# Four graph layers on one chip: order of norms, turns and columns at the join of layers 1 and 2

**Profiler page.** The page is one execution under the profiler, slowest core; times in us unless marked ns, Lnnn a source line. Parts: engine busy times, 40 slices in busy tenths (PEclk is TensorE's granted clock), DMA queues, the critical chain, the costliest instruction groups (busy, mean ns, idle before and its releaser), DMA issues.

```text
span 123.8 us, 2852 instructions; the slowest of 8 cores (122.2 to 123.8 us)
## 1 busy us (share of the span) xinstructions
PE 114.8 (93%) x1017; PEld 90.3 (73%) x1017; DVE 99.5 (80%) x293; ACT 79.7 (64%) x155; POOL 54.1 (44%) x87
## 2 busy tenths in 40 slices
PE   4999999998999998999996999999999999999990
PEld 4987365533665597979996699999973443999990
DVE  0478888899798898885789679999867797899982
ACT  4038467986865667799946559920395778979530
POOL 2169964999999974440278100006760000000040
PEclk9999999999999999999999999999999999999999
DMA  2760899999999989995000000000000000000014
GB/s 55 183 208 0 125 115 153 161 158 154 236 139 166 199 168 190 136 196 107 3 5 0 0 0 0 0 5 0 0 0 8 0 0 0 0 5 0 8 54 124
DMA packets 24881, 9.47 MB, mean 76 GB/s; under 512 B 21408, under 2 KB 23584, under 8 KB 24864
## 3 DMA queue, kind: packets, MB, share of 16 engines
q1 hardware_dynamic: 23296, 6.95, 32.7%
q0 software_dynamic: 1152, 2.10, 11.8%
q10 hardware_dynamic: 416, 0.20, 0.6%
HBM read 5.57 MB, written 0.52 MB: 49 GB/s over the span
## 4 chain that ended last, share of the span: by engine, by line
PE 45%; DVE 17%; DMA 15%; ACT 9%; POOL 6%; issue 5%; SPq 0%; DVEq 0%; ACTq 0%
DMA pT<-src_lo 6%; DMA code<-in_adj 5%; DMA xs<-in_x 4%; DVE weighed_late L1819 4%; PE turned L1186 4%; PE scores L1039 3%; PE scores L1186 3%; PE scores L1042 3%; PE out_ps L1186 2%; POOL rstd L759 2%; DVE z L1819 2%; ACT hn L1341 2%; POOL src_lo L802 2%; PE scores L1204 1%; DVE stats L1607 1%
## 5 line engine op out<-in xcount | busy, mean ns | idle before, releaser
L1341 ACT ACTIVATE hn<-xs,norm_bias,rstd 128x128 f32<-128x128 f32 x22 | 9.3, 484 | 14.3 <-POOL norm_bias L769 13.2
L802 POOL TENSOR_TENSOR src_lo<-probs,src_hi 128x1024 f16<-128x1024 f32 x6 | 12.8, 2131 | 0.5
L759 POOL TENSOR_TENSOR rstd<-mean_var,minus_half 128x4 f32<-128x4 f32 (+2 forms) x12 | 10.1, 841 | 6.5 <-DVE mean_var L1611 6.5
L872 POOL TENSOR_TENSOR xs<-xs,upd 128x256 f32<-128x256 f32 x2 | 1.5, 750 | 25.4 <-ACT upd L1462 25.4
L1490 ACT ACTIVATE probs<-z,exp_bias 128x1024 f32<-128x1024 f32 x8 | 9.2, 1152 | 4.1 <-DVE exp_bias L1546 2.9
L893 PE MATMUL out_ps<-ident 128*128 128x128 f32 x54 | 9.5, 356 | 1.6 <-POOL ident L749 1.6
L1404 ACT ACTIVATE src_lo<-scores 128x512 f32<-128x512 f32 x12 | 7.0, 592 | 5.2 <-DVE scores L1738 5.2
L893 PEld LDWEIGHTS out_ps<-ident 128*128 128x128 f32 x54 | 9.1, 268 | 1.6 <-POOL ident L749 1.6
L1480 ACT ACTIVATE squares<-code,minus_half 128x1024 bf16<-128x1024 f16 x8 | 9.3, 1163 | 0.6
L1607 DVE BATCH_NORM_STATS2 stats<-xs 128x6 f32<-128x128 f32 x22 | 5.1, 283 | 5.5 <-DMA xs<-in_x 5.1
L1738 DVE COPY_PREDICATED scores<-code,scores 128x512 f32<-128x512 int16 x12 | 8.2, 690 | 1.4 <-DMA code<-in_adj 0.8
(11 more groups left out here) (326 smaller groups left out, 374.2 us busy)
## 6 DMA issues: line engine op xcount, KB each, us to landing
code<-in_adj POOLq DMA_DIRECT2D x8, 256.0 KB, 11.3
xs<-in_x SPq DMA_DIRECT2D x2, 256.0 KB, 4.4
w_later<-in_later SPq DMA_DIRECT2D x1, 384.0 KB, 6.3
w_early<-in_early SPq DMA_DIRECT2D x1, 256.0 KB, 5.8
out_x<-xs SPq DMA_DIRECT2D x2, 128.0 KB, 2.1
w_early<-in_early SPq DMA_DIRECT2D x1, 195.5 KB, 5.9
codeT<-code SPq DMA_TRANSPOSE x8, 3.4
out_x<-xs ACTq DMA_DIRECT2D x1, 128.0 KB, 2.2
```

The lines of the kernel that those rows point to most:

```text
L759: ins = nc.gpsimd.tensor_tensor(rstd[:, b:e], mean_var[:, b:e, 1], minus_half[:, b:e], ALU.pow)
L802: nc.gpsimd.tensor_tensor(lo, probs[:, t % 2, :], hi, ALU.subtract).then_inc(crossed_lo, 1)
L1341: ins = nc.scalar.activation(hn[:, r, :], xs[:, r, :], ACT.Relu, scale=rstd[:, r:r + 1], bias=norm_bias[:, r:r + 1])
```

**Old kernel.**

| what | before |
|---|---|
| time, median of 3 (lowest to highest) | 125.39 us (124.94 to 125.66) |
| time of the profiled execution | 125.65 us |
| its span on the slowest core, core 1 | 123.8 us (cores 122.2 to 123.8) |
| mean granted TensorE clock of the cores | 0.996 to 1.0 |
| busy: TensorE, VectorE, ScalarE, GpSimd | 114.8, 99.5, 79.7, 54.1 us |
| chain that ended last: TensorE, VectorE, ScalarE, GpSimd | 45%, 17%, 9%, 6% |
| dummy products at the join, 12 (24 passes) | 64.01 to 66.91 us |

**Task.**

```python
h = jnp.maximum(_layernorm(x), 0.0); x = x + layer0(h, adj)
h = jnp.maximum(_layernorm(x), 0.0)
x = x + leaky_relu(h @ B + mean_over_neighbours(h) @ W, 0.1)      # layer 1
h = jnp.maximum(_layernorm(x), 0.0)
Wh = h @ W2; s_i = Wh @ a_src; s_j = Wh @ a_dst                   # layer 2
e = leaky_relu(s_i[:, None] + s_j[None, :], 0.2); e = where(adj == 0, -inf, e)
x = x + softmax(e) @ Wh
h = jnp.maximum(_layernorm(x), 0.0); x = x + layer3(h, adj)
```

**Patch.** Tiles 4 to 7 of layer 2 are normalised by VectorE in one operation from mean and `rstd`, without a bias and without the separate centring; the norm of tiles 0 to 3 stays on ScalarE and is signalled by pairs. GpSimd makes the bias of tiles 0 to 3 ahead of the addition `own` of tiles 6 and 7. The statistics of tiles 6 and 7 come ahead of the norm of 4 and 5. The low half and the columns of tiles 0 to 3 come ahead of the norm and the turn of tiles 6 and 7, and three and two dummy products stand between the turns.

```diff
-CENTRED = ((1, 7, 8), (2, 6, 8), (3, 6, 8))
-ON_DVE = ((1, 7, 8), (2, 6, 8), (3, 6, 8))
+CENTRED = ((1, 7, 8), (3, 6, 8))
+ON_DVE = ((1, 7, 8), (2, 4, 6), (2, 6, 8), (3, 6, 8))
+BY_PAIRS = ((1, 0, 4), (2, 0, 4))
...
+UNBIASED = ((2, 4, 6), (2, 6, 8))
...
-    if (layer, b, e) == (1, 0, 4):
-        return [("norm", 1, 0, 2, "act"), ("norm", 1, 2, 4, "act")]
+    if (layer, b, e) in BY_PAIRS:
+        return [("norm", layer, b, b + 2, "act"), ("norm", layer, b + 2, e, "act")]
...
-    order += [("degree", 6, 8), ("mean", 6, 8), ("leaky", 4, 6), ("own", 6, 8), ("shift_norm", 2) + g0]
+    order += [("degree", 6, 8), ("mean", 6, 8), ("leaky", 4, 6), ("shift_norm", 2) + g0, ("own", 6, 8)]
     order += [("x_add", 4, 6, "dve")]
     order += [("stats", 2) + g1, ("rstd", 2) + g1, ("leaky", 6, 8), ("x_add", 6, 8, "dve")]
-    order += norm(2, *g0) + [("fill",) + t0] + norm(2, *g1) + [("fill",) + t1]
-    order += [("stats", 2) + g2, ("rstd", 2) + g2]
-    order += norm(2, *g2) + [("empty",) + t0, ("fill",) + t2]
+    order += norm(2, *g0) + [("fill",) + t0, ("warm", 3, (2,) + g1, OUT), ("stats", 2) + g2, ("rstd", 2) + g2] + norm(2, *g1) + [("fill",) + t1]
+    order += [("empty",) + t0] + ([] if all_types else [("fill", "columns", 2) + g0 + (0,), ("warm", 2, (2,) + g1, OUT)])
+    order += norm(2, *g2) + [("fill",) + t2]
...
-    order = [("fill",) + r0, ("fill",) + c0, ("empty",) + t[0], ("empty",) + t[1], ("fill",) + c1, ("fill",) + c2]
+    order = [("fill",) + r0, ("empty",) + t[0], ("empty",) + t[1], ("fill",) + c1, ("fill",) + c2]
...
-                            if ev[1:] not in CENTRED + NEGATED_BY_DVE:
+                            if ev[1:] not in CENTRED + UNBIASED + NEGATED_BY_DVE:
                                 nc.gpsimd.tensor_scalar(minus_mean[:, b:e], mean_var[:, b:e, 0], -1.0, None, ALU.mult
                                                         ).then_inc(rstd_step, 1)
                             ins = nc.gpsimd.tensor_tensor(rstd[:, b:e], mean_var[:, b:e, 1], minus_half[:, b:e], ALU.pow)
-                            if ev[1:] in CENTRED:
+                            if ev[1:] in CENTRED + UNBIASED:
                                 ins.then_inc(rstd_done, 1)
                                 continue
...
-                            if layer == DIRECT_LAYER:
+                            direct = layer == 0 or rstds[rstd_of(layer, b, e) - 1] in UNBIASED
...
-                                if layer == DIRECT_LAYER:
+                                if direct:
                                     ins = nc.vector.tensor_scalar(hn[:, r, :], xs[:, r, :], mean_var[:, r, 0:1],
                                                                   rstd[:, r:r + 1], ALU.subtract, ALU.mult)
```

More of the change, by code:

```diff
@@ L65 @@
 PAIRS = tuple((b, b + 2) for b in range(0, R, 2))
-CENTRED = ((1, 7, 8), (2, 6, 8), (3, 6, 8))
-ON_DVE = ((1, 7, 8), (2, 6, 8), (3, 6, 8))
+CENTRED = ((1, 7, 8), (3, 6, 8))
+ON_DVE = ((1, 7, 8), (2, 4, 6), (2, 6, 8), (3, 6, 8))
+BY_PAIRS = ((1, 0, 4), (2, 0, 4))
 SHIFTED_LATER = ((2, 0, 4),)
 NEGATED_BY_DVE = ((0, 0, 4), (0, 4, 8), (2, 0, 4))
-DIRECT_LAYER = 0
+UNBIASED = ((2, 4, 6), (2, 6, 8))
 EARLY_ROWS = 4
@@ L602, in rstd_steps @@
             def rstd_steps(k):
-                return sum(0 if st in CENTRED else 1 if st in NEGATED_BY_DVE else 2 for st in rstds[:k + 1])
+                return sum(0 if st in CENTRED + UNBIASED else 1 if st in NEGATED_BY_DVE else 2 for st in rstds[:k + 1])
             def negations(k):
@@ L1334, in _ @@
                             if is_centred(layer, b):
-                                act.wait_ge(centred, layer)
+                                act.wait_ge(centred, len([st for st in CENTRED if st[0] <= layer]))
                             for r in range(b, e):
@@ L1626, in _ @@
                             _, layer, b, e, _ = ev
-                            if layer == DIRECT_LAYER:
+                            direct = layer == 0 or rstds[rstd_of(layer, b, e) - 1] in UNBIASED
+                            if layer == 0 and rstds[rstd_of(layer, b, e) - 1] not in UNBIASED:
                                 dve.wait_ge(rstd_step, rstd_steps(rstd_of(layer, b, e) - 1))
@@ L1631, in _ @@
                             if is_centred(layer, b):
-                                dve.wait_ge(centred, layer)
+                                dve.wait_ge(centred, len([st for st in CENTRED if st[0] <= layer]))
                             for r in range(b, e):
```

**Forecast.** The prediction took VectorE's serial work at the join as the bound: the last low half 0.3 us later, less some 0.2 us from early columns, sums to +0.1 us, carried one to one, giving 125.5 us, range 124.9 to 126.2.

**Effect.** The edit cost 1.4% of the run time.

The changed kernel takes 127.02 us (median of 5 runs, 126.55 to 127.53) against 125.39 us (5 runs, 124.94 to 125.66). The ratio is 1.0141, with a 95% interval of 1.0114 to 1.0168: slower by 1.4%, outside the range of the prediction. The profiled execution took 127.08 us, its span was 125.2 us on core 1.

A forecast was written before the change was run, and what follows sets the result against it.

The forecast's parts named there:

- VectorE's series at the join: After the statistics of tiles 6 and 7, VectorE's norms and low half run serially to 69.5 us, about 0.5 us later.
- GpSimd's power: At the join, the power that released the old scaling of tiles 6 and 7 at 68.50 us was claimed hidden.
- what comes back: Before the peak, some 0.2 us is regained because the columns of tiles 0 to 3 are already done.
- The sum is +0.1 us: Net join cost: last low half 0.3 us later, some 0.2 us back; VectorE carries it one to one through the weighing.
- The way to faster: VectorE reaches the norms without those waits and the columns' head start counts whole: about 124.9 us; chance of faster 0.16.
- The way to slower: Last turn waits for two dummies and row product delays last columns: another 0.5 us, 126.1 us; chance of slower 0.24.

**Why the prediction was wrong.**

The prediction was 125.5 us, with 124.9 to 126.2 as the range; the kernel took 127.02 us against 125.39 us.

**What was right: VectorE's series at the join.** The prediction said that ScalarE's norms would start about 0.7 us earlier and bring nothing, as VectorE must now make the norms of tiles 4 and 5, a low half and the norms of tiles 6 and 7 one after another. Measured from the last degrees, ScalarE's norms start 0.68 us earlier on core 1 (1.18 instead of 1.86 us), the statistics of tiles 6 and 7 end 0.08 us later (0.1 was allowed), the norms of tiles 6 and 7 end 0.45 us later (0.5), and the last low half 0.35 us later (0.3). GpSimd's power is hidden, as was said.

**Slightly off: what comes back.** It let 0.2 us come back because the columns of the first tiles are done early, for a sum of +0.1 us. On core 1 0.13 us came back; in the mean of the eight cores the join, from the reciprocal of the last degrees to the first reduction for the peak, grew from 6.74 to 6.94 us, +0.20 us. From the peak to the end of the computation both kernels need 50.67 us, so it is indeed carried one to one. This is 0.16% of the time. A version of the changed kernel with two more waits of ScalarE, which removed the loss behind the computation, kept the same join and gave a ratio of 1.0006 (0.9987 to 1.0026), which can't be told from no change.

**The step that failed: "The sum is +0.1 us".** The sum held only the join. It took for granted that behind the last computation nothing changes, because no line of the diff runs there. The loss lies mostly there: between the end of the computation and the end of the span the mean of the cores went from 2.32 to 3.33 us, +1.01 us, five times what the join cost. The main cause of the slower time is that the change makes ScalarE's program two instructions shorter, and that with it a fetch of 8 KB of ScalarE's code moved. Before, it ran at 113 to 115 us, when no other traffic but one more fetch was about; now it starts 0.5 to 0.6 us behind the last computation, beside the last store. With two idle waits given to ScalarE, far from the join, the changed kernel took 125.14 us against 125.07 us, and the fetch was back at 113 us; with two idle waits of ScalarE taken from the kernel before, that one took 126.46 us, and its fetch ran at 121 us. So the length of ScalarE's program alone makes and removes the loss.

**Where the late fetch starts, and what stays open.** On all eight cores of the changed kernel it starts 0.47 to 0.56 us behind the branch with which ScalarE ends its pass (121.0 us on core 1, fetch at 121.47 us). In the kernel before ScalarE comes by the same branch at 121.65 us, and no fetch follows it; the next one comes at 123.6 us, behind ScalarE's last drain. This reads as if code that was brought early before were now fetched only at the end of the pass; that it is the same code the trace does not say. Between 114.85 us, where the fetch lay on core 1, and that branch ScalarE still starts two activations that scale by the fading factor, four that divide the results, and two stores. A shift by two instructions does not by itself reach over these eight, and why two instructions decide where the block is fetched no run shows.

**How the fetch costs time.** Two things wait for the fetch. One is the last store. Over the cores of the changed kernel its landing time goes with the time that the fetch took:

| core | 6 | 7 | 2 | 3 | 5 | 0 | 4 | 1 |
|---|---|---|---|---|---|---|---|---|
| fetch, us | 0.84 | 0.84 | 0.88 | 1.28 | 1.58 | 1.73 | 1.91 | 2.26 |
| last store, issue to landing, us | 2.1 | 2.0 | 2.1 | 2.5 | 2.8 | 3.1 | 3.1 | 3.5 |

Before, it landed after 1.8 to 2.1 us on every core. Here it lands 0.6 to 0.8 us behind the end of the fetch on every core. The packets show how. The transfers of core 1 of the changed kernel from 121.4 to 122.5 us, then from 122.5 to 123.6 us and from 123.6 to 124.5 us:

```profile
q1 hardware_dynamic: 152, 0.07, 21.7%
q14 instruction: 1, 0.01, 12.9%
```

```profile
q14 instruction: 1, 0.01, 3.0%
```

```profile
DMA packets 9, 0.00 MB, mean 5 GB/s; under 512 B 1, under 2 KB 9, under 8 KB 9
...
q1 hardware_dynamic: 9, 0.00, 1.9%
```

The single packet of the late fetch starts at 121.47 us and takes 2.26 us, to 123.73 us. The store's packets stop at 122.3 us, all but nine: eight of 512 B and a short one, a sixteenth of the 64 KB. The first of these nine starts at 123.73 us, as the fetch ends. On seven of the eight cores exactly these nine packets are left, and the first of them starts within 0.01 us of the end of the fetch; on core 2, where the fetch took 0.88 us, more of the store is still under way then. With two waits of ScalarE taken from the kernel before, the same nine packets are left on all eight cores. So a sixteenth of the store stood behind the fetch. What makes the fetch itself take 0.84 us on one core and 2.26 us on another is not shown; no run took the last store away to see the fetch alone.

The other is ScalarE itself, and it arrives later than the store. From its second branch at the end to its last drain it takes 0.50 us on core 1 before, and 3.08 us after; the drain comes 0.8 to 1.2 us behind the end of the fetch on every core. On seven of the eight cores it is the last engine to reach the common end, 0.19 to 0.25 us behind SyncE, which waits for the store; on core 4 SyncE is last by 0.02 us. So a store that lands in time would not have given the loss back while ScalarE waited: the late fetch holds up both, by nearly the same time. In the profiled executions the mean core's span grew by 1.2 us and the median time of the runs by 1.6 us. As the metric takes the slowest of eight cores, a fetch that differs so much from core to core counts for more than its mean; how much of the 0.4 us between the two this makes was not measured.

The Trainium skill, page "Runtime: NRT & Kernel Launch", section "Instruction fetch mechanics", says that a sequencer fetches the next block by a DMA queue of its own while it runs the present one, in blocks of 16 KiB, and that crossing into one is mostly hidden. The traces agree that code comes in blocks by DMA while the engines run; that ScalarE has a queue to itself they do not show. They show 16 KB blocks on queue 8, but 8 KB blocks on queue 14, where ScalarE's are; and hidden the fetch was only at 113 us, not at 121 us, where it cost 1.2% in the kernel before with two waits less. The page "DMA: Bandwidth & Descriptors", section "Queues, rings and completion order", says that each DMA engine serves its queues in turn, a whole packet at a time. The nine packets that start when the fetch's one packet has ended (123.73 us) fit with it; the trace does not name the DMA engine of a packet.

**Neither way that was named occurred.** The way to faster was that the columns' head start counts whole, but 0.13 us of it came back on core 1. The way to slower was that the last turn waits for the dummies and the row product holds up the last columns, for another 0.5 us and a time of 126.1 us (on top of the sum of +0.1 us that makes 126.0 us). The chain of waits of the changed kernel does pass through the dummies, the products with no use that the change puts between the turns (L894; start, us, what):

```profile
67.49 0.41 PE scores L969 x2
...
68.31 0.55 PE out_ps L894 x4
68.86 0.23 PE scores L969 x2
69.09 0.02 issue
69.11 0.39 ACT hT_hi L1366
69.51 0.02 issue
69.53 0.44 DVE hT_lo L1656
69.97 0.05 issue
70.01 0.20 PE turned L981 x2
```

The turn of tiles 6 and 7 starts behind four passes of dummies, which looks like 0.1 to 0.2 us of loss. But with the dummies taken out of the changed kernel the join took the same 6.92 to 6.94 us on the cores at full clock. The prediction did not weigh the clock at all: in the profiled execution with the dummies all eight cores kept the full clock through the join; in the one without them three of eight fell to the lower level (1.2 GHz) for 3.41 us and lost 0.6 to 0.7 us each behind the peak, and that kernel took 127.42 us. The row product was done before the last low half was there.

**What to carry to other kernels.**

When a kernel of about 100 us has been tuned down to fractions of a microsecond, the number of instructions of each engine is an input of its own: look in the profile for fetches of code near the end or near a transfer on the path, before and after, and move them by an idle wait or two before judging a change. Cut the span into stretches on all cores before explaining a difference; here three of four stretches were equal within 0.2 us and the loss stood in the one that the diff does not touch. An engine taken off a chain whose next engine is fully busy brings nothing: ScalarE came 0.68 us earlier, and VectorE's longer series cost 0.20 us.

**What the runs showed of the hardware that was not expected.**

- Removing two instructions that only wait made a kernel of 125.07 us slower by 1.2% (126.46 us), as an 8 KB fetch of code moved from 113 us to 121 us.
- A fetch of 8 KB of code took 0.3 to 0.6 us at 113 us, and 0.84 to 2.26 us beside the last store, whose landing went from about 1.9 us to as much as 3.5 us. A sixteenth of that store, nine packets, started only when the fetch had ended.
- ScalarE took 3.08 us instead of 0.50 us from its second branch at the end to its last drain (core 1) when the fetch of its code came that late.
- Without the dummies TensorE was busy for 2.98 of the 4 us from 64 to 68 us on core 2, ahead of the fall of the clock at 68.6 us; with them for 3.79, and the clock did not fall. The kernel before was busy for no more in that stretch (2.74 us on that core), and its clock did not fall in the profiled execution; what sets the two apart the runs do not show.
